# A gated delta-rule loop: v's second half parted round the output turn, merge copies ahead of first taps, solve ahead of q/k

### Which function is being tuned?

```python
qkvz = hidden_states @ W_qkvz            # per key head: q, k, two v, two z
ba = hidden_states @ W_ba
...
conv = sum((xp[:, j:j + Tv, :] * conv_w[:, j] for j in range(CONV_K)))   # 4 taps over time, q, k, v
conv = _silu(conv)
...
def step(S, inp):
    q_t, k_t, v_t, a_t, b_t = inp
    S = S * a_t[..., None, None]
    err = jnp.einsum('bhkv,bhk->bhv', S, k_t)
    v_new = (v_t - err) * b_t[..., None]
    S = S + k_t[..., None] * v_new[..., None, :]
    o = jnp.einsum('bhkv,bhk->bhv', S, q_t)
    return (S, o)
...
og = o * _silu(z)
og = og * jax.lax.rsqrt(jnp.mean(og * og, axis=-1, keepdims=True) + EPS) * norm_weight
return og.reshape(Bv, Tv, VDIM) @ W_out
```

### Which lines change?

In merge steps the second half of v's product (t = 1) is parted by its contraction: the three matmuls of k = 0 stay ahead of the output's turn, the three of k = 1 go behind merge stage 1. ScalarE's copies of merge stage 1 go ahead of the first taps of v, the first taps of q/k go from the start of the step to behind those of v, and the copies of stage 3, silu of v and the first Y go up. In plain steps `pe_solve` 0 and the turn of v go in front of the product of q/k, both halves of v behind `pe_solve` 1, and ScalarE's order follows. In the last two heads silu of z goes ahead of the sums of squares in plain steps. No operation is added or removed.

```diff
-            def pe_v(kh, p, b, t):
+            def pe_v(kh, p, b, t, ks=range(KC)):
...
-                for k in range(KC):
+                for k in ks:
...
-                if t == 1:
+                if t == 1 and KC - 1 in ks:
                     last.then_inc(sem("v_mm"), 1)
...
                 if gram:
                     pe_gram0(*gram)
                     pe_gram1(*gram)
+                if not merges(b):
+                    pe_solve(kh, p, b, 0)
+                    pe_behind_solve(kh, b)
+                    if vt:
+                        pe_vt(*vt, now - 1)
                 if qk:
                     pe_qk(*qk, 0)
                     pe_qk(*qk, 1)
...
                     pe_merge(kh, p, b, 0)
                     if vz:
-                        pe_v(*vz, 1)
+                        pe_v(*vz, 1, (0,))
                     pe_before_ot(kh, b)
                     if last:
                         pe_ot(*last, 2 * (now + 2))
                     pe_merge(kh, p, b, 1)
+                    if vz:
+                        pe_v(*vz, 1, (1,))
                     if last:
                         pe_f(*last, 0)
                     pe_merge(kh, p, b, 2)
...
                 else:
-                    pe_solve(kh, p, b, 0)
-                    pe_behind_solve(kh, b)
-                    if vt:
-                        pe_vt(*vt, now - 1)
+                    pe_solve(kh, p, b, 1)
                     if vz:
                         pe_v(*vz, 0)
-                    pe_solve(kh, p, b, 1)
-                    if vz:
                         pe_v(*vz, 1)
                     pe_before_ot(kh, b)
                     pe_ot(*last, 2 * (now + 3))
...
-                if b == B - 1:
-                    act_ogn(*last)
-                if qk:
-                    act_tap0(*qk, "qk", bQK, cqk, 0)
                 if merges(b):
                     if last:
                         act_ogn(*last)
...
                     act_before_ots(kh, b)
                     if last:
                         act_ots(*last)
+                    act_merge(kh, p, b, 1)
                     if vz:
                         act_tap0(*vz, "v", bV, cv, 2)
-                    act_merge(kh, p, b, 1)
+                    if qk:
+                        act_tap0(*qk, "qk", bQK, cqk, 0)
                     act_merge(kh, p, b, 2)
+                    act_merge(kh, p, b, 3)
                     if vz:
                         act_silu_v(*vz)
+                    act_y(kh, p, b, 0)
                     splits(kh, p, b, act_split_qk, act_split_vz)
-                    act_merge(kh, p, b, 3)
                     if qk:
                         act_silu_qk(*qk)
-                    act_y(kh, p, b, 0)
                     if vz:
                         act_silu_z(*vz)
                     act_y(kh, p, b, 1)
...
                     act_y(kh, p, b, 0)
                     if vt:
                         act_vs(*vt)
+                    if b == B - 1:
+                        act_ogn(*last)
+                    if qk:
+                        act_tap0(*qk, "qk", bQK, cqk, 0)
                     if b < B - 1:
                         act_ogn(*last)
...
                     if vz:
                         act_silu_v(*vz)
+                    if vz and kh >= NKH - 2:
+                        act_silu_z(*vz)
                     act_ss(kh, p, b)
-                    if vz:
+                    if vz and kh < NKH - 2:
                         act_silu_z(*vz)
```

### Where does the old version spend its time?

How to read it: one execution, slowest core, us unless ns; L and a number is a source line. 1 busy time by engine, 2 the same in 40 slices (tenths; PEclk the granted TensorE clock), 3 DMA queues, 4 the chain that set the end, 5 groups by cost and what they waited for, 6 DMA issues and landing times. The chain is left out here.

```text
span 1302.8 us, 30469 instructions
## 1 busy us (share of the span) xinstructions
PE 1187.9 (91%) x10744; PEld 1013.3 (78%) x10744; DVE 916.1 (70%) x2304; ACT 827.1 (63%) x2289; POOL 745.0 (57%) x1187
## 2 busy tenths in 40 slices
PE   7797999999999999999999999999998787998976
PEld 6686887887878787888888888878787677776754
DVE  6786877787878687878778787878682414337763
ACT  6244767676767676767677676767675545227973
POOL 2285858585767777686858585867765601104211
PEclk8677999999999999999999999999997878999997
DMA  5213142404131312122231404041214130002000
GB/s 173 66 49 71 43 106 9 109 11 105 22 93 27 86 36 79 37 78 47 68 69 46 109 6 111 13 101 26 48 35 120 24 105 1 1 1 70 2 17 17
DMA packets 143430, 72.82 MB, mean 56 GB/s; under 512 B 116744, under 2 KB 132624, under 8 KB 141360
## 3 DMA queue, kind: packets, MB, share of 16 engines
q1 hardware_dynamic: 143280, 70.89, 21.8%
HBM read 57.06 MB, written 13.78 MB: 54 GB/s over the span
## 5 line engine op out<-in xcount | busy, mean ns | idle before, releaser
L1017 POOL TENSOR_TENSOR tmp<-Dm,Tn 64x31 f32<-64x31 f32 (+15 forms) x496 | 258.9, 522 | 103.6 <-DMA Dm<-blk_in_scratch 69.5
L1020 POOL TENSOR_TENSOR Tn<-Tn,tmp 64x31 f32<-64x31 f32 (+15 forms) x496 | 286.1, 577 | 38.9
L826 DVE SCALAR_TENSOR_TENSOR cv<-bank,cw,cv 128x255 f32<-128x255 f32 (+2 forms) x384 | 155.1, 472 | 106.7 <-ACT cv L629 106.7
L992 POOL TENSOR_TENSOR ro<-ss,mhalf 128x4 f32<-128x4 f32 x64 | 68.0, 1062 | 193.4 <-issue 129.2
L826 DVE SCALAR_TENSOR_TENSOR cqk<-bank,cw,cqk 128x255 f32<-128x255 f32 (+2 forms) x384 | 154.9, 472 | 10.0 <-ACT cqk L629 10.0
L886 DVE SCALAR_TENSOR_TENSOR BP<-bank,cj,E 128x512 f32<-128x512 f32 (+1 forms) x256 | 140.4, 611 | 2.5 <-DVE cj L871 0.3
L454 PE MATMUL bank<-wo,OTs 128*128 128x256 f32 x512 | 136.3, 400 | 4.4
L691 ACT ACTIVATE junk<-og 128x129 f32<-128x129 f32 x256 | 79.6, 311 | 56.9 <-issue 44.3
L454 PEld LDWEIGHTS bank<-wo,OTs 128*128 128x128 f32 x512 | 91.7, 194 | 18.9 <-ACT OTs L722 7.7
L629 ACT ACTIVATE cqk<-bank,cw 128x256 f32<-128x256 f32 x128 | 53.4, 468 | 80.2 <-PE bank L308 80.2
L699 ACT ACTIVATE ogn<-og,ro 128x128 f32<-128x128 f32 x256 | 82.0, 400 | 29.4 <-POOL ro L992 29.4
(11 more groups left out here) (210 smaller groups left out, 3415.6 us busy)
## 6 DMA issues: line engine op xcount, KB each, us to landing
rvz<-in_L_attn_W_qkvz SPq DMA_DIRECT2D x16, 512.0 KB, 4.3
x<-alpha_scratch SPq DMA_DIRECT2D x8, 1024.0 KB, 6.4
alb<-alpha_scratch SPq DMA_DIRECT2D x7, 1024.0 KB, 6.1
rqk<-in_L_attn_W_qkvz SPq DMA_DIRECT2D x16, 256.0 KB, 2.6
wo<-in_L_attn_W_out SPq DMA_DIRECT2D x16, 256.0 KB, 5.0
blk_in_scratch<-BP SPq DMA_DIRECT2D x256, 16.0 KB, 1.5
tinv_scratch<-Tn SPq DMA_DIRECT2D x32, 128.0 KB, 2.1
tinv_t_scratch<-Tt SPq DMA_DIRECT2D x32, 128.0 KB, 2.2
```

Of the source, the lines that this page charges most:

```text
L826: nc.vector.scalar_tensor_tensor(d, bk[:, t * T:(t + 1) * T - s], cw[p][:, first + t, TAPS - 1 - s:TAPS - s], d, ALU.mult, ALU.add).then_i ...
L1017: pool_step_done(nc.gpsimd.tensor_tensor(t, Dm[:, j, j + 1:BLK].unsqueeze(2).broadcast_to([SLOTS, r, c]), Tn[:, j, 0:c].unsqueeze(1).broad ...
L1020: pool_step_done(nc.gpsimd.tensor_tensor(Tn[:, j + 1:BLK, 0:c], Tn[:, j + 1:BLK, 0:c], t, ALU.subtract), kh * NTS + 2 * j + 4)
```

### How long did it take before?

| | |
|---|---|
| median of 3 runs | 1305.46 us |
| profiled execution, its own time | 1304.87 us |
| its span in the trace | 1302.8 us |
| TensorE matmul busy | 1187.9 us, 91% |
| TensorE weight loads | 1013.3 us, 78% |
| VectorE busy | 916.1 us, 70% |
| ScalarE busy | 827.1 us, 63% |
| GpSimd busy | 745.0 us, 57% |
| mean granted TensorE clock | 0.952 |

### What did the forecast say?

The prediction took TensorE's in-order stream to set the pace in the loop over heads, idle weight-loader slots being lost time. It summed 25 us (merge steps) + 5 (plain steps) - 3 (VectorE) = 27 us, giving 1278 us, range 1262 to 1300.

### Did it help?

Faster: a run takes 2.4% less time than it did.

The changed kernel took 1271.17 us (median of 4 runs, 1269.33 to 1275.38). Its ratio to the kernel before is 0.9757, 95% interval 0.9723 to 0.9791: faster by 2.4%. The two profiled executions lie 32 us apart, the two medians 34. One run of the kernel before at 1470.58 us was disturbed; the ratio leaves it out.

The account below looks back on a forecast made before the run.

Parts of the forecast that it names:

- cost on VectorE: Merge steps: v's taps start later, which costs VectorE slack; minus 3 us.
- this hole: TensorE's 1.20 us idle before merge stage 2, with ScalarE's copies standing behind v's two first taps; it should close.
- Its 0.84 us: Merge steps on ScalarE: stage 1 copies put in front come 0.84 us sooner, by q/k's two first taps.
- The filler of 0.36 us: Merge steps on TensorE: three matmuls, about 0.36 us, laid into the 1.20 us hole before merge stage 2.
- The wait ahead of stage 3: Merge steps: q/k taps go in front of the L679 copy, whose 0.33 us wait should grow by about 0.3 us.
- The 0.8 to 0.9 us net for a merge step: Net gain per merge step; 32 steps, the last two heads with less to do, give 25 us.
- The plain part: Plain steps: R and VectorE's taps some 0.7 us sooner, taking most of the 0.6 us wait for v's taps; about 5 us.
- the way to the other side: Merge steps: VectorE, handed v's taps up to 0.9 us later, delays R and outputs; 0.4 us net, 1318 us; slower 0.09.

### Why was the prediction right, and which of its steps missed?

The forecast was 27 us less, 1278 us in 1262 to 1300; measured were 1271 us and 2.4% less. The loop alone gave 27.3 us, the rest came outside it, most of it with a slightly higher granted clock. A head (four steps: b = 0 and 1 with merging, b = 2 and 3 plain; 16 heads in all) went from 61.34 to 59.68 us in the steady part. That the sum came so near is partly luck. The forecast had about 22 us from the merge steps after the cost on VectorE and 5 us from the plain steps; the merge steps gave 1.83 us a head, some 29 us, and the plain steps took back 0.17 us a head, some 3 us.

**The main cause** is the order of ScalarE's work in merge steps: the copies that TensorE waits for now stand ahead of work that waits for others. TensorE's idle time ahead of merge stage 2 fell from 1.20 to 0.34 us in each of the 26 merge steps looked at (of 32), and the stage starts 1.15 us earlier in the step. Putting the copies of stage 1 back behind v's first taps, with all else left changed, took the whole gain away (1313 us, ratio 1.0058 to the kernel before). The forecast named this hole and its cause, and that held. Its 0.84 us are read from the row of q/k's first taps; the copies stood behind those of v, which take the same time (0.83 us).

**The step that missed** is the claim that the copies' place ahead of v's taps brings its 0.84 us by itself. Made alone in the kernel before, that move shortens the way to stage 2 by 0.73 us, and yet the kernel took 1358 us, 4% more than before: silu of v then waited 1.54 us for VectorE's taps, with the copy of stage 3 behind it in ScalarE's order, TensorE stood for 1.5 to 2.0 us at the solves, and behind the longer of these waits the granted clock fell to 0.50 in all but the first full head. The change also puts that copy ahead of silu of v and the first Y (ScalarE's copy of the first solve's product) ahead of the weights' split, which the forecast did not count at all. With these moves and the first one together, and nothing else, the kernel was 0.7% faster than before (1295 us). What was not counted is what keeps the gain of the move that was.

**The filler of 0.36 us.** The forecast laid three of v's matmuls into the hole. In the changed kernel with v's half whole again, merge steps free of other waits were 0.35 us longer, just that size, but only 0.32 of 0.70 us a head were left in the mean. The rest came back in the wait of the output's turn for the scaled outputs, which the forecast did not see: 0.29 us in b = 1 and 0.10 in b = 2. The time rose by 8 to 11 us, and 5 of them lie in the loop's 16 heads by this measure.

**The wait ahead of stage 3** was to grow by 0.3 us, as q/k's first taps now stand in front of its copy. It grew from 0.33 to 0.41 us. The 0.8 to 0.9 us net for a merge step came out as 0.93 us in b = 0 and 0.90 in b = 1, but from other terms: the way up to stage 2 gave 1.15 us, the second solve came 1.41 us sooner as Y now stands earlier, and waits behind it (R, and a second Y) took the rest back in b = 0. In b = 1 five heads of nine gained 1.19 us, and the other four lost 0.4 to 0.9 of it in the output's turn.

**The plain part** was given 5 us for an earlier R and taps, 0.6 us a head at most. Alone in the kernel before it was worth 0.31 us a head in the steps, and a ratio of 0.9939 (0.991 to 0.9967). The wait for v's taps fell only from 0.63 to 0.46 us. Inside the changed kernel it is worth 10 us (0.9835 without it against 0.9757), for a reason that was not in the forecast: with short merge steps ScalarE waits longer for `ro`, the factor that scales the outputs and comes from GpSimd, and in the old order Y stood behind that wait, which cost TensorE 0.7 us at the second solve in b = 3. The gains of the parts don't add up: the moves of the copies and of Y alone (0.59 us a head) and the plain part alone (0.31) are 0.90 of 1.66 us. Parting v adds 0.32. That leaves 0.44 us for the plain part's surplus, which was 0.53 us when it was taken out of the whole, and for the later place of q/k's first taps, which was not run by itself.

**The cost on VectorE** was set at 3 us with no row behind it, and its enlarged form was the way to the other side (0.4 us net a merge step, 1318 us). VectorE did get v's taps later, and the third solve's wait for R grew from 0.31 to 0.45 us, 0.14 us in each of 32 steps, 4.5 us. The danger was real, but it came through ScalarE's order (the kernel of 1358 us with the first move alone), where silu of v waits for VectorE's taps, rather than through R and the outputs.

**What the forecast did not see:** step b = 2 grew from 12.61 to 12.94 us in the mean. The output's turn waits there for the scaled outputs, 0.87 us instead of 0.55, and those wait for `ro`. GpSimd makes `ro` behind a part of the inversion whose work did not get shorter with the head, so in b = 2 it starts 1.9 us after its input is ready instead of 1.2. ScalarE's wait for `ro` went from 16.4 us in 11 times to 31.9 us in 31 times over 700 us. The plain part is not the reason: without it b = 2 still took 12.91 us. Whether another order of ScalarE or an earlier power on GpSimd would take this wait away was not tried.

### What carries over to other kernels?

When a copy is moved ahead of other work on an engine that runs in order, follow the displaced work to its next consumer, and look at what else stands behind that consumer in the same order; here the first move alone was worse than none (1358 against 1305 us), and moving up what then stood behind silu of v and the split, added to it, was worth 63 us. Among tightly fitted steps, judge a part both alone and by taking it out of the whole: the same edit was worth 0.31 us a head alone and 0.84 us with the others. A step's length against before is no price of its part either, as it holds what the other parts have pushed into it. And where a step takes two lengths by turns, neither its median nor one timeline is its price: here most steps b = 1 gained 1.19 us, the mean of all 0.90.

### What was not expected of the hardware?

With the stage 1 copies moved ahead of v's first taps in the kernel before and nothing else (1358 us), TensorE's granted clock fell to 0.50 once a head in steps b = 1, after a wait of 2.00 us in a stream that is otherwise dense, and stayed there with the loader busy for all of 675 to 677.5 us. In the first full head the same wait of 2.00 us did not bring it down. The wait of 1.48 us in b = 0 had a fall behind it once, at 264.6 us, and none in the heads after that. The waits of 1.20 us before each stage 2 of the kernel before had none; its steady loop was at 1.00. With the copies put back behind v's taps in the changed kernel (1313 us), each merge step has a wait of 1.67 us, and from 240 us on six of them had a fall to 0.50 while the others, with the same waits up to there, had none. So in these traces the length of a wait alone does not tell whether the clock falls. What a fall costs differs too: 1.0 to 1.3 us in the first of these kernels, 2.5 to 3.0 us in the second, where the clock stayed at 0.50 for 6.8 us. It adds to the wait that comes before it.
